# A two-layer masked-attention kernel: the spread of the row maximum moves behind the value product, row ends are spaced out, score pairs move into the change of layers, and the last block ends tile by tile

## The chip, the cores and the metric

The kernel runs on one NeuronCore of a Trainium2 chip. The metric is the device time of one execution in microseconds; the smaller, the better. Engines are called TensorE (PE in the profile; PEld are its weight loads), VectorE (DVE), ScalarE (ACT), GpSimd (POOL) and SyncE (SP, which only issues DMAs here).

## The reference

Two layers of masked attention over 4096 rows of width 256, each followed by a residual sum and a layer norm:

```python
# layer 0; lQ, gQ, es, eV come from masked_x; lK, lV from x; gK, gV from the mean of x
local_scores = jnp.where(adj_matrix, lQ @ lK.T * scale, -1000000000.0)
max_score = jnp.maximum(jnp.max(local_scores, axis=1, keepdims=True), jnp.maximum(global_scores, es))
le, ge, ee = exp(local_scores - max_score), exp(global_scores - max_score), exp(es - max_score)
denom = sum(le) + ge + ee
res = le / denom @ lV + ge / denom * gV + ee / denom * eV
x = _layernorm(x + jnp.maximum(res, masked_x))
# layer 1; q, k, v are products of the new x; the mask is the adjacency transposed
scores = jnp.where(adjacency.T, q @ k.T, NEG)
attn = jnp.where(mask, softmax(scores, axis=1), 0.0)
x = _layernorm(x + attn @ v)
```

## The kernel before

**Tiling.** A layer has 8 blocks of 512 queries and 32 key chunks of 128, taken two at a time: 16 pairs a block, so 128 pairs a layer and 256 in all, numbered g. Block b of the text runs from 0 to 15; blocks 8 to 15 are layer 1. Every fp32 operand of a product is split into a high and a low fp32r half, and a product is three matmuls (high x high, high x low, low x high). Scores of a pair are 12 matmuls of 512 columns into two PSUM banks (L583, from `scores`); the value product of a pair is 24 matmuls (L741 to L743: 2 chunks x 4 query tiles x 3) that add into `acc`, one PSUM bank for each of the 4 query tiles.

**Order.** The order is written out by hand: each engine has a program of its own that calls `step(t)` for t from -20 to 267, and semaphores tie them together. In step t TensorE makes the value product of pair t and then the scores of pair t + 20 (LEAD); the scores wait in 20 SBUF slots. VectorE adds the mask to the scores (`mask_scores`, L1020), keeps a running maximum (`running_max`, L1034), and subtracts the maximum from pair t + 2 (`shift_scores`, L1063). ScalarE builds the mask (`mask_pair`), takes the exponential of pair t + 2 in place (`exp_pair`, L863) and copies it as high half (`probs_high`, L816). POOL subtracts to make the low half (`probs_low`, L543). The value product of pair g waits for that low half and for the values, which a DMA brings into `vring`, a ring of 3. `probs_hi` is a ring of 3 too: the high half of pair g waits for the value product of g - 3.

**The maximum of a block.** When the block's last scores are in, `max_transposes` (L718, four transposes) brings the running maximum into rows at step 16b - 3, behind the value product; `set_max` on VectorE reduces it (L1041), raises it to a floor in layer 1 (L1048) or to other scores in layer 0, and spreads it by a copy into `max_rows` (L1051). `max_broadcast` (L724, four transposes) puts that back into PSUM at the start of step 16b - 2, ahead of its value product. `shift_scores` of the block's first pair (step 16b - 2) waits for it, and reads it from PSUM for all 16 pairs.

**Row ends.** Step offsets count from the block's first pair. At offset 15 `acc_rows` (ScalarE, two copies, L816) takes `acc` to `accs` in SBUF, between the exponential and the high half; TensorE's next block waits for it. From offset 16 on VectorE runs `epilogue(b, e)` at the end of step 16 + e: in layer 1 `row_weights` (e = 0), `add_product` (1, L1109), `row_stats` (2, L1130), `row_aggr` (3, L1135), `set_shift` (4, L1139); in layer 0 they stand at 0 to 9. Between the last two POOL's `inverse_std` adds eps and takes the power -0.5 (L548, L551), at offset 16 + 3 in layer 1 and 16 + 8 in layer 0, behind `probs_low`; ScalarE's `norm` (L887, four instructions) follows at + 4 and + 9, then SP stores the rows.

**The change of layers.** Layer 1's keys and values are made of layer 0's rows. Key blocks 0 to 4 are transposed in steps 96 to 104, 5 at 107, 6 at 122 (L608, from `key_products`), and 7 after step 127, when block 7's rows are normed. Scores 140 and 141 are made at steps 124 and 125 (LATE), the six of BETWEEN (142 to 147) after step 127, in a stretch that also makes the 16 value pairs of layer 1: TensorE multiplies, ScalarE and VectorE write the halves into a `vring` place (`values_high`, `values_low`), SP stores it (L408), and the place is free when the store has landed. TensorE's 3 score banks are filled in one order for all of these (`Banks`): a bank is taken again when VectorE has emptied it.

**The end.** From step 236 on there are no scores left. The last block ends as every other: `acc_rows` copies all four tiles, VectorE, POOL and ScalarE do the row ends, and one DMA stores 512 rows.

## Time and profile before

| | us |
|---|---|
| median of 3 executions (lowest, highest) | 1701.74 (1701.28, 1702.88) |
| profiled execution | 1702.86 |
| its span | 1701.1 |
| TensorE matmul busy | 1634.8 (96%) |
| TensorE weight loads busy | 1471.5 (87%) |
| VectorE busy | 1193.2 (70%) |
| ScalarE busy | 898.2 (53%) |
| POOL busy | 666.6 (39%) |
| chain that ended last, share of TensorE | 83% |

Busy times are sums of an engine's instructions over the span; matmuls are pipelined, so that two of them overlap, and a busy TensorE isn't one at its peak. "The chain that ended last" follows the last instruction back to what released it, step by step. In a view of instructions a bracket such as [2.35 <-POOL probs_lo L543] means that the engine was idle for 2.35 us before it, until that instruction let it go.

### The profile page before, as it was taken

Reading aid. Unit: us, or ns where it says so; the run is one execution under the profiler, and the core shown is the slowest. Engines: PE = TensorE matmul, PEld = TensorE weight load, DVE = VectorE, ACT = ScalarE, POOL = GpSimd, SP = SyncE. Lnnn points to the kernel's source line nnn. Section 1 sums busy time; section 2 is a strip of 40 time slices with the busy share of each in tenths; the row PEclk is TensorE's granted clock in tenths of the full one; section 3 lists DMA queues with packets and bytes.
Section 4 is the critical chain, followed back from the end, with each engine's and each line's share of the span. In section 5 each row is a group of like instructions: output and inputs, shape, how many; then the busy total and the mean of one; then the engine's idle time right before and its main releaser. Section 6 shows DMA issues by size and latency. Waiting matters only on the chain.

```text
span 1701.1 us, 25810 instructions
## 1 busy us (share of the span) xinstructions
PE 1634.8 (96%) x10372; PEld 1471.5 (87%) x10372; DVE 1193.2 (70%) x1614; ACT 898.2 (53%) x993; POOL 666.6 (39%) x308
## 2 busy tenths in 40 slices
PE   7999999999999999999999899999999999999976
PEld 5888889898988989888889788988889898988976
DVE  4777677687777868777775676767676676767672
ACT  3335465555555555555554455655555554655554
POOL 4004344343434434343442143434344343434455
PEclk9999999999999999999999999999999999999988
DMA  9345435444543544553445533433344343433333
GB/s 258 117 132 155 128 114 154 134 137 144 148 132 119 150 142 137 168 155 118 137 131 195 187 116 118 125 118 114 118 132 128 118 124 119 129 118 121 125 121 128
DMA packets 179431, 232.31 MB, mean 137 GB/s; under 512 B 74992, under 2 KB 137840, under 8 KB 179312
## 3 DMA queue, kind: packets, MB, share of 16 engines
q1 hardware_dynamic: 179312, 230.66, 44.3%
q8 instruction: 82, 1.34, 0.3%
q14 instruction: 37, 0.30, 0.1%
HBM read 183.37 MB, written 30.47 MB: 126 GB/s over the span
## 4 chain that ended last, share of the span: by engine, by line
PE 83%; DVE 9%; ACT 3%; issue 2%; POOL 1%; DMA 1%; SPq 0%; POOLq 0%; ACTq 0%; DVEq 0%
PE ps_s L583 43%; PE ps_acc L741 13%; PE ps_acc L743 13%; PE ps_acc L742 13%; DVE max_rows L1051 2%; DVE slots L1063 1%; ACT slots L863 1%; DVE slots L1020 1%; POOL probs_lo L543 1%; ACT probs_hi L816 1%; DVE run L1034 1%; DVE row_max L1041 1%; DVE accs L1109 1%; PE ps_s L724 1%; DVE keys_lo L966 1%
## 5 line engine op out<-in xcount | busy, mean ns | idle before, releaser
L543 POOL TENSOR_TENSOR probs_lo<-slots,probs_hi 128x1024 fp32r<-128x1024 f32 x256 | 629.3, 2459 | 978.5 <-ACT probs_hi L816 978.4
L583 PE MATMUL ps_s<-q_split,keys_hi 128*128 128x512 f32 x2048 | 642.9, 395 | 8.1 <-DVE keys_lo L966 3.1
L863 ACT ACTIVATE slots<-slots 128x1024 f32<-128x1024 f32 x256 | 271.6, 1061 | 618.4 <-DVE slots L1063 618.3
L741 PE MATMUL ps_acc<-vring,probs_hi 128*128 128x258 f32 x2048 | 585.8, 286 | 9.7 <-POOL probs_lo L543 8.2
L743 PE MATMUL ps_acc<-vring,probs_lo 128*128 128x258 f32 x2048 | 581.8, 284 | 0.0
L742 PE MATMUL ps_acc<-vring,probs_hi 128*128 128x256 f32 x2048 | 579.9, 283 | 0.0
L1020 DVE TENSOR_TENSOR slots<-ps_s,mask 128x512 f32<-128x512 f32 x512 | 349.2, 689 | 308.0 <-PE ps_s L583 302.5
L583 PEld LDWEIGHTS ps_s<-q_split,keys_hi 128*128 128x128 f32 x2048 | 366.3, 188 | 85.7 <-DVE q_split L966 10.2
L741 PEld LDWEIGHTS ps_acc<-vring,probs_hi 128*128 128x128 f32 x2048 | 388.4, 190 | 20.0 <-issue 11.4
L583 PE MATMUL ps_s<-q_split,keys_lo 128*128 128x512 f32 x1024 | 403.1, 394 | 0.0
L742 PEld LDWEIGHTS ps_acc<-vring,probs_hi 128*128 128x128 f32 x2048 | 392.1, 191 | 9.9
L743 PEld LDWEIGHTS ps_acc<-vring,probs_lo 128*128 128x128 f32 x2048 | 390.6, 191 | 0.0
L1063 DVE TENSOR_TENSOR slots<-slots,ps_s 128x1024 f32<-128x1024 f32 x256 | 308.8, 1210 | 1.2 <-PE ps_s L724 1.2
L816 ACT ACTIVATE probs_hi<-slots 128x1024 fp32r<-128x1024 f32 x256 | 271.5, 1061 | 14.2 <-PE ps_acc L743 6.7
L1034 DVE TENSOR_TENSOR run<-run,slots 128x1024 f32<-128x1024 f32 x224 | 276.9, 1236 | 1.1
L816 ACT ACTIVATE mask<-adj 128x1024 bf16<-128x1024 uint8 x256 | 266.9, 1043 | 5.0 <-DVE slots L1020 4.9
L583 PEld LDWEIGHTS ps_s<-q_split,keys_lo 128*128 128x128 f32 x1024 | 192.3, 188 | 43.7
L966 DVE TENSOR_TENSOR q_split<-ps_s,q_split 128x512 fp32r<-128x512 f32 x48 | 30.9, 686 | 60.9 <-ACT q_split L816 60.9
L583 PE MATMUL ps_s<-w_v,keys_hi 128*128 128x256 f32 x256 | 48.9, 290 | 1.3 <-DVE vring L966 1.2
L887 ACT ACTIVATE accs<-accs,shift,rstd 128x256 f32<-128x256 f32 x64 | 33.2, 590 | 26.4 <-DVE shift L1139 26.4
L816 ACT ACTIVATE vring<-ps_s 128x512 fp32r<-128x512 f32 x32 | 19.2, 599 | 52.8 <-PE ps_s L583 41.2
L583 PEld LDWEIGHTS ps_s<-w_v,keys_hi 128*128 128x128 f32 x256 | 40.9, 194 | 4.2 <-DVE vring L966 2.1
(109 smaller groups left out, 709.9 us busy)
## 6 DMA issues: line engine op xcount, KB each, us to landing
vring<-v_kept SPq DMA_DIRECT2D x256, 514.0 KB, 3.5
v_kept<-vring SPq DMA_DIRECT2D x32, 514.0 KB, 3.7
adj<-in_adj_dram SPq DMA_DIRECT2D x64, 256.0 KB, 3.9
rows_max<-in_L_gnn_masked_x_dram SPq DMA_DIRECT2D x16, 512.0 KB, 5.5
xslab<-in_x_dram SPq DMA_DIRECT2D x8, 512.0 KB, 8.5
e_kept<-ebuf SPq DMA_DIRECT2D x8, 512.0 KB, 3.6
ebuf<-e_kept SPq DMA_DIRECT2D x8, 512.0 KB, 4.7
x_rows<-accs SPq DMA_DIRECT2D x8, 512.0 KB, 4.5
```

The costliest lines, as they stand in the source:

```text
L543: nc.gpsimd.tensor_tensor(probs_lo[:, g % SLOTS], pair_slot(g), f32(probs_hi[:, g % RING]), ALU.subtract).then_inc(p_lo, 1)
L583: last = nc.tensor.matmul(dst, lhs(i, h), rhs(j, h), start=n == 0, stop=n == len(terms) - 1)
L741: nc.tensor.matmul(acc[:, j, 0:W], hi, v[:, 0:W], start=first, stop=False, skip_group_check=True)
L742: nc.tensor.matmul(acc[:, j, 0:D], hi, v[:, W:ROW], start=False, stop=False, skip_group_check=True)
L743: last = nc.tensor.matmul(acc[:, j, 0:W], lo, v[:, 0:W], start=False, stop=final, skip_group_check=True)
L816: return nc.scalar.activation(dst, src, ACT.Copy, **kw)
L863: nc.scalar.activation(pair_slot(g), pair_slot(g), ACT.Exp).then_inc(exped, 1)
L966: return nc.vector.tensor_tensor(dst, src, f32(hi_half), ALU.subtract)
L1020: nc.vector.tensor_tensor(slots[:, g % SLOTS, par * QB:(par + 1) * QB], bank(n), mask[:, g % 2, par], ALU.add).then_inc(bank_done, 1)
L1034: nc.vector.tensor_tensor(run[:], before, pair_slot(g), ALU.max).then_inc(run_step, 1)
L1051: nc.vector.tensor_copy(max_rows[:], spread).then_inc(max_set, 1)
L1063: nc.vector.tensor_tensor(s, s, by, ALU.subtract).then_inc(shifted, 1)
```

## The change

It moves work; the arithmetic stays, but for the floor of layer 1's maximum, which goes into the first running maximum of each block.

- `max_broadcast` stands behind the value product of its step. The last block's transposes and broadcast come one step earlier (236 and 237), and `shift_scores` of pair 239 moves to step 236 with them.
- VectorE does the running maximum ahead of the shift where the shift is that of a block's first pair.
- `acc_rows` stands behind `probs_high`. Row ends are spaced out: in layer 1 `epilogue` stands at 1, 2, 3, 4 and 6, `inverse_std` at 5 and ahead of `probs_low`, `norm` at 7, the store at 8; in layer 0 `set_shift` at 10, `inverse_std` at 9, `norm` at 11, the store at 12. Key blocks 5 and 6 move to steps 109 and 125.
- Scores 140 and 141 leave steps 124 and 125 and stand behind the value pairs 5 and 8 of the change of layers; the order behind them is shifted, with value pair 12 behind key block 7.
- The last value product goes tile by tile; each tile has its own semaphore, its own row ends on VectorE (reading `acc` in PSUM), POOL's power for it, a norm on VectorE and a store.

```diff
-LATE = {STEPS - 4: STEPS + 12, STEPS - 3: STEPS + 13}
-BETWEEN = range(STEPS + 14, STEPS + LEAD)
+BETWEEN = range(STEPS + 12, STEPS + LEAD)
...
-    return {STEPS - 21: (1, 5), STEPS - 6: (1, 6)}.get(step)
+    return {STEPS - 19: (1, 5), STEPS - 3: (1, 6)}.get(step)
...
+def joined_at(step):
+    b = block_at(step, -3)
+    if step == TOTAL - LEAD:
+        return 2 * BLOCKS - 1
+    return b if b not in (BLOCKS, 2 * BLOCKS - 1) else None
+
+def broadcast_at(step):
+    b = block_at(step, -2)
+    if step == TOTAL - LEAD + 1:
+        return 2 * BLOCKS - 1
+    return b if b not in (BLOCKS, 2 * BLOCKS - 1) else None
...
         def _(sp):
+            for j in range(QT):
+                sp.wait_ge(tile_out, j + 1)
+                first = (BLOCKS - 1) * QB + j * P
+                sp.dma_start(out[first:first + P, :], accs[:, j, 0:D]).then_inc(out_rows, 16)
...
         def _(pool):
+            def inverse_std_of(j):
+                b = 2 * BLOCKS - 1
+                pool.wait_ge(aggr_set, QT * b + j + 1)
+                nc.gpsimd.tensor_tensor(var_eps[:, j:j + 1], mean_var[:, j, 1:2], eps[:, 0:1], ALU.add).then_inc(var_set, 1)
+                pool.wait_ge(var_set, b + 1 + j)
+                if j == 0:
+                    pool.wait_ge(normed, b)
+                nc.gpsimd.tensor_tensor(rstd[:, j:j + 1], var_eps[:, j:j + 1], minus_half[:, 0:1], ALU.pow).then_inc(rstd_set, 1)
...
             def step(t):
+                b = block_at(t, PAIRS + 9)
+                if b is not None and b < BLOCKS - 1:
+                    inverse_std(b)
+                b = block_at(t, PAIRS + 5)
+                if b is not None and BLOCKS <= b < 2 * BLOCKS - 1:
+                    inverse_std(b)
                 if shifted_at(t) is not None:
                     probs_low(shifted_at(t))
...
         def _(pe):
+                if g < TOTAL - 1:
+                    for par in range(2):
+                        for j in range(QT):
+                            last = tile_product(j, par)
+                    last.then_inc(pv_mm, 1)
+                else:
                     for j in range(QT):
+                        tile_product(j, 0)
+                        tile_product(j, 1).then_inc(tile_mm, 1)
...
             def step(t):
-                b = block_at(t, -2)
-                if b is not None and b != BLOCKS:
-                    max_broadcast(b)
                 if t >= 0:
                     values_product(t)
+                if broadcast_at(t) is not None:
+                    max_broadcast(broadcast_at(t))
...
-            for i in range(13):
+            for i in range(12):
                 value_products(1, i)
+                if i in (5, 8):
+                    scores(BETWEEN[i // 8])
             key_products(1, BLOCKS - 1)
+            value_products(1, 12)
             value_products(1, 13)
-            scores(BETWEEN[0])
-            scores(BETWEEN[1])
+            scores(BETWEEN[2])
+            scores(BETWEEN[3])
             value_products(1, 14)
             value_products(1, 15)
-            scores(BETWEEN[2])
+            scores(BETWEEN[4])
             max_transposes(BLOCKS)
-            scores(BETWEEN[3])
+            scores(BETWEEN[5])
             max_broadcast(BLOCKS)
-            scores(BETWEEN[4])
-            scores(BETWEEN[5])
+            scores(BETWEEN[6])
+            scores(BETWEEN[7])
...
         def _(act):
                 if g is not None:
                     exp_pair(g)
+                    probs_high(g)
                 b = block_at(t, PAIRS - 1)
-                if b is not None:
+                if b is not None and b < 2 * BLOCKS - 1:
                     acc_rows(b)
-                if g is not None:
-                    probs_high(g)
...
+            mask_pair(BETWEEN[0])
+            mask_pair(BETWEEN[1])
+            for i in range(12):
                 values_high(1, i)
             norm(BLOCKS - 1)
             keys_high(1, BLOCKS - 1)
+            values_high(1, 12)
...
         def _(dve):
+            def last_rows_of(j):
+                b = 2 * BLOCKS - 1
+                dve.wait_ge(tile_mm, j + 1)
+                nc.vector.tensor_scalar(den[:, 0, j:j + 1], acc[:, j, D:D + 1], TINY, None, ALU.max).then_inc(tile_den, 1)
...
+                nc.vector.reciprocal(rden[:, j:j + 1], den[:, 0, j:j + 1]).then_inc(tile_den, 1)
...
+                nc.vector.scalar_tensor_tensor(out=accs[:, j, 0:D], in0=acc[:, j, 0:D], scalar=rden[:, j:j + 1],
+                                               in1=tile_of(rows_max, j), op0=ALU.mult, op1=ALU.add).then_inc(tile_den, 1)
...
+                nc.vector.bn_stats(stats[:, j], accs[:, j, 0:D]).then_inc(stats_set, 1)
...
+                nc.vector.bn_aggr(mean_var[:, j], stats[:, j]).then_inc(aggr_set, 1)
+
+            def last_norm_of(j):
+                dve.wait_ge(rstd_set, 2 * BLOCKS + j)
+                nc.vector.tensor_scalar(accs[:, j, 0:D], accs[:, j, 0:D], mean_var[:, j, 0:1], rstd[:, j:j + 1],
+                                        ALU.subtract, ALU.mult).then_inc(tile_out, 1)
...
             def step(t):
                 s, p = scored_at(t - 1), shifted_at(t)
+                max_first = s is not None and (s % PAIRS == PAIRS - 1 or p is not None and p % PAIRS == 0)
                 if s is not None:
                     mask_scores(s)
-                    if s % PAIRS == PAIRS - 1:
+                    if max_first:
                         running_max(s)
-                if p is not None:
+                if p is not None and t != TOTAL - LEAD + 1:
                     shift_scores(p)
-                if s is not None and s % PAIRS < PAIRS - 1:
+                if t == TOTAL - LEAD:
+                    shift_scores(p + 1)
+                if s is not None and not max_first:
                     running_max(s)
...
+            for j in range(QT):
+                last_rows_of(j)
+                if j:
+                    last_norm_of(j - 1)
+            last_norm_of(QT - 1)
```

## Rows read from the trace of the kernel before

**Rows 1.** Stages: window, length, busy (count) per engine, clock, DMA share, GB/s.

```profile
core 0: us, PE busy (x) PEld busy (x) DVE busy (x) ACT busy (x) POOL busy (x), PEclk, DMA share, GB/s
...
1000.00:1600.00 600.00, 595.23 (x3758) 536.61 (x3758) 413.10 (x524) 333.95 (x352) 253.39 (x114) 1.00 0.40 122
1600.00:1702.00 102.00, 77.41 (x567) 75.00 (x565) 51.67 (x63) 48.87 (x54) 52.87 (x25) 0.89 0.38 124
```

**Rows 2.** TensorE's waits: who waited for whom, total us, times, longest.

```profile
PE ps_s L724 <- DVE max_rows L1051: 15.1, 14, 4.9
```

**Rows 3.** The chain around block 14's maximum: start, us, what.

```profile
1332.95 2.75 PE ps_s L583 x12
...
1338.59 0.45 PE ps_s L718 x4
...
1339.99 2.52 DVE max_rows L1051
...
1342.56 0.66 PE ps_s L724 x4
```

**Rows 4.** The page's costliest groups: busy us, mean ns of one, then idle before.

```profile
L543 POOL TENSOR_TENSOR probs_lo<-slots,probs_hi 128x1024 fp32r<-128x1024 f32 x256 | 629.3, 2459 | 978.5 <-ACT probs_hi L816 978.4
...
L863 ACT ACTIVATE slots<-slots 128x1024 f32<-128x1024 f32 x256 | 271.6, 1061 | 618.4 <-DVE slots L1063 618.3
...
L1034 DVE TENSOR_TENSOR run<-run,slots 128x1024 f32<-128x1024 f32 x224 | 276.9, 1236 | 1.1
```

**Rows 5.** The view of line 1063: duration ns min/median/max, first and last start.

```profile
L1063 DVE TENSOR_TENSOR slots<-slots,ps_s x256: 1180/1210/1222, 127.4 to 1663.4; 128x1024 f32<-128x1024 f32 x128
```

**Rows 6.** Windows of the last block's steps, columns as in rows 1.

```profile
1650.00:1652.20 2.20, 2.20 (x12) 2.20 (x12) 0.14 (x1) 0.34 (x1) 2.12 (x4) 0.52 0.00 0
1668.00:1680.00 12.00, 12.00 (x102) 12.00 (x101) 0.00 (x0) 8.04 (x8) 10.02 (x5) 1.00 0.60 188
```

**Rows 7.** TensorE in order of time, last steps: start, us, instruction, idle before.

```profile
1612.63 0.28 PE L741 MATMUL ps_acc<-vring,probs_hi 128*128 128x258 f32 x1
...
1623.90 1.11 PE L724 MATMUL ps_s<-ident,max_rows 128*128 128x128 f32 x4 [4.92 <-DVE max_rows L1051]
...
1648.46 0.36 PE L741 MATMUL ps_acc<-vring,probs_hi 128*128 128x258 f32 x1 [2.65 <-POOL probs_lo L543]
...
1661.18 0.36 PE L741 MATMUL ps_acc<-vring,probs_hi 128*128 128x258 f32 x1 [2.35 <-POOL probs_lo L543]
```

**Rows 8.** TensorE in order of time, the first value product.

```profile
133.41 0.35 PE L741 MATMUL ps_acc<-vring,probs_hi 128*128 128x258 f32 x1 [0.69 <-issue]
```

**Rows 9.** TensorE in order of time, around the change of layers.

```profile
893.01 1.09 PE L608 MATMUL ps_s<-ident,accs 128*128 128x128 f32 x8 [2.54 <-ACT accs L887]
...
944.20 1.97 PE L608 MATMUL ps_s<-ident,accs 128*128 128x128 f32 x8 [4.56 <-ACT accs L887]
...
984.45 0.35 PE L741 MATMUL ps_acc<-vring,probs_hi 128*128 128x258 f32 x1 [1.53 <-POOL probs_lo L543]
```

**Rows 10.** The chain around the change of layers, columns as in rows 3.

```profile
894.10 4.50 PE ps_s L583 x12
...
929.45 3.62 DMA v_kept<-vring
```

**Rows 11.** ScalarE, VectorE and POOL in order of time, the last block's row ends.

```profile
1688.94 1.09 ACT L816 ACTIVATE accs<-ps_acc 128x516 f32<-128x516 f32 x2 [7.55 <-PE ps_acc L743]
...
1690.48 1.67 DVE L1109 SCALAR_TENSOR_TENSOR accs<-accs,rden,rows_max 128x256 f32<-128x256 f32 x4
...
1694.37 1.01 POOL L551 TENSOR_TENSOR rstd<-var_eps,minus_half 128x4 f32<-128x4 f32 x1
...
1695.61 2.08 ACT L887 ACTIVATE accs<-accs,shift,rstd 128x256 f32<-128x256 f32 x4 [5.57 <-DVE shift L1139]
```

**Rows 12.** POOL in order of time, the low halves of pairs 238 and 239.

```profile
1618.90 4.65 POOL L543 TENSOR_TENSOR probs_lo<-slots,probs_hi 128x1024 fp32r<-128x1024 f32 x2 [5.25 <-ACT probs_hi L816]
```

**Rows 13.** VectorE in order of time, block 14's row ends.

```profile
1634.95 7.61 DVE L1109 SCALAR_TENSOR_TENSOR accs<-accs,rden,rows_max 128x256 f32<-128x256 f32 x4
...
1652.06 2.37 DVE L1139 SCALAR_TENSOR_TENSOR shift<-mean_var,rstd 128x4 f32<-128x4 f32 x1 [4.54 <-POOL rstd L551]
```

More of the change, by code:

```diff
@@ L126, in __init__ @@
             if step == STEPS - 1:
[L127 removed]
+                for i in range(12):
                     self.add("values", 1, i)
+                    if i in (5, 8):
+                        self.halves("scores", BETWEEN[i // 8])
                 self.halves("keys", 1, BLOCKS - 1)
+                self.add("values", 1, 12)
                 self.add("values", 1, 13)
[L131 to L132 removed]
+                self.halves("scores", BETWEEN[2])
+                self.halves("scores", BETWEEN[3])
                 self.add("values", 1, 14)
                 self.add("values", 1, 15)
[L135 removed]
+                for g in BETWEEN[4:]:
                     self.halves("scores", g)
@@ L732, in values_product, with tile_product @@
                     pe.wait_ge(mean_set, 5)
-                for par in range(2):
+                def tile_product(j, par):
                     first, final = i == 0 and par == 0, i == PAIRS - 1 and par == 1
                     v = vring[:, ring, par * ROW:(par + 1) * ROW]
-                    for j in range(QT):
-                        if first and j % 2 == 0:
-                            wait_past(pe, acc_out, 2 * b - 1 + j // 2)
-                        part = slice(par * QB + j * P, par * QB + (j + 1) * P)
-                        hi, lo = probs_hi[:, ring, part], probs_lo[:, g % SLOTS, part]
-                        nc.tensor.matmul(acc[:, j, 0:W], hi, v[:, 0:W], start=first, stop=False, skip_group_check=True)
-                        nc.tensor.matmul(acc[:, j, 0:D], hi, v[:, W:ROW], start=False, stop=False, skip_group_check=True)
-                        last = nc.tensor.matmul(acc[:, j, 0:W], lo, v[:, 0:W], start=False, stop=final,
-                                                skip_group_check=True)
@@ L745, in values_product @@
-                last.then_inc(pv_mm, 1)
+                    if first and j % 2 == 0:
+                        wait_past(pe, acc_out, 2 * b - 1 + j // 2)
+                    part = slice(par * QB + j * P, par * QB + (j + 1) * P)
+                    hi, lo = probs_hi[:, ring, part], probs_lo[:, g % SLOTS, part]
+                    nc.tensor.matmul(acc[:, j, 0:W], hi, v[:, 0:W], start=first, stop=False, skip_group_check=True)
+                    nc.tensor.matmul(acc[:, j, 0:D], hi, v[:, W:ROW], start=False, stop=False, skip_group_check=True)
@@ L762, in step @@
                     query_products(queries_at(t))
-                b = block_at(t, -3)
-                if b is not None and b != BLOCKS:
-                    max_transposes(b)
+                if joined_at(t) is not None:
+                    max_transposes(joined_at(t))
                 if scored_at(t) is not None:
@@ L1185, in step @@
-                if b is not None and b != BLOCKS:
-                    set_max(b)
+                if joined_at(t) is not None:
+                    set_max(joined_at(t))
                 if keys_at(t):
@@ L1198, in step @@
                     b = block_at(t, PAIRS + e)
-                    if b is not None and b != BLOCKS - 1:
+                    if b is not None and b not in (BLOCKS - 1, 2 * BLOCKS - 1):
                         epilogue(b, e)
```

125 lines of the change are left out of this document (68 added, 57 removed).

## The prediction

> **What bounds the kernel now.** Start with the stages [rows 1]. In 600 us of the second layer's blocks TensorE is busy for 595.2, so in the loops there is only its waiting to win; the last 102 us leave it idle for 24.6, at a granted clock of 0.89. The second view, TensorE's waits [rows 2], names the loops' idle time: 15.1 us in 14 waits ahead of L724, the transposes of the spread maximum, the longest 4.9 us. The third is the chain through one such place [rows 3]: transposes 0.45, the spread copy of 2.52 us, then L724. The other engines do a pair in little time [rows 4]: exponential 1.06 (the high half, as wide, counts the same), running maximum 1.24, POOL's low half 2.46 us; the shift takes 1.21 [rows 5]. TensorE's own part of a pair is 24 value matmuls, at the high clock 12.00/102 = 0.118 us each, so 2.8 to 2.9 us, at the low one 2.20/12 = 0.18 each [rows 6], and the scores with 2.75 us [rows 3].
>
> **Part 1: the spread behind the value product.** Before, TensorE finishes the scores, waits for the copy and only then multiplies values. L724's transposes take 0.66 us after such a wait, those of L718, which wait for nothing, 0.45 [rows 3]. The wait is 0.77 us in most: 15.1 less the long 4.92 [rows 7] is 10.2 over 13 waits. With a 2.9 us value product between, the copy has ended 2.1 us before TensorE asks for it. Gain 0.77 + 0.21 = 0.98 us at 13 boundaries, **-12.7 us**. What hides the later transposes is the slack of the next block's first probabilities: they start about 2 us later, and shift 1.21, exponential and high half 1.06 each and low half 2.46 are with hand-overs 6 us, while TensorE has scores, a value product and scores to do, 2.75 + 2.9 + 2.75 = 8.4 us. So 2.4 us are left; beyond them each us costs one. The running maximum ahead of the shift (1.24 us) uses time in which VectorE would wait for the transposes. Only at the very first block no value product precedes: TensorE already waits 0.69 us for the first low half [rows 8], and the running maximum ahead of the shift adds its pitch, **+1.1 us**. The floor folded into the first running maximum saves one small instruction off the path: nothing. `acc_rows` behind `probs_high` starts up to 1.06 us later; TensorE needs its first half (0.6) one score pair, 2.75 us, after its value product: about 0.5 us are left over, and if that cover is gone it costs at most 1.06 us a block.
>
> **Part 2: the change of layers.** Before, key block 6 is transposed at step 122 and TensorE waits 2.54 us for its row ends [rows 9]; behind the wait 12 query matmuls take 4.50 us where 12 score matmuls as wide take 2.75 [rows 3, 10]. With the norm two steps later but the keys three steps later (step 125), three value products (8.7 us) cover it: 2.54 + 1.75 + 0.2 on the transposes = 4.5 us. The two score pairs of steps 124 and 125 move behind value products 5 and 8. That wins nothing in itself: 5.5 us of work fill a stretch paced by something else, the ring of three staging buffers: high and low half about 0.6 each (half of the widths in rows 4), a store of 3.62 us [rows 10], so some 5.3 us with hand-overs per three products, against 4.3 of matmuls, and VectorE's row ends in between. I followed the new order by hand. ScalarE now makes two masks (about 1 us each) ahead of the first high half, which pushes the ring back by 2 us; the key transposes of block 7 still wait for their norm, which stands behind the twelfth high half, about 2.8 instead of 4.56 us [rows 9], and a low clock follows as before. The last scores find their masks ready, and VectorE enters the layer some 3 us less behind, so that the 1.53 us wait at 984 [rows 9] should go. Together 6.8 + 1.5: **-8.3 us**, of which the 4.5 are firm. Bounds: -3 (masks and pairs eat the ring's slack) and -12 (its waits vanish).
>
> **Part 3: the last block's steps.** The last scores end at 1612.6 and 20 value products are left: 20 x 2.9 = 58 us, 59 with two sets of transposes. They end at 1688.9 [rows 7, 11]: 17 us of loss. These are waits of 4.92, 2.65 and 2.35 us [rows 7], each with some 15 matmuls at half clock behind it (0.18 against 0.118, with the start 1.3 to 1.9 us [rows 6]), and small ones. In the new order the last transposes stand one step earlier, and TensorE waits only for the low half of pair 238, the first of the two that POOL begins at 1618.90 [rows 12]: until 1621.4, where it now waits until 1623.9; its own work ends at 1619.4, so 2.0 in place of 4.92 us. Whether the spread copy meets POOL there moves this by 0.4. The 2.65 us wait comes from `add_product`: four instructions, 7.61 us [rows 13] where 1.67 is usual [rows 11], because POOL was running when they began. The new order puts ScalarE's copy of the accumulators behind the high half, so POOL's next low half begins two ScalarE instructions (2.1 us) after that copy, and `add_product` one shift and two small instructions (1.6 us) after it: VectorE comes first by 0.5 us. The 2.35 us wait comes from `set_shift`, which waits 4.54 us for POOL's power and then takes 2.37 itself [rows 13]; it now has two more shifts ahead of it. By hand the products end 14 us earlier; I take off 1.4 for one slow stretch: **-12.6 us**. Bounds: -5.5 (one full stall stays, and smaller ones) and -14.
>
> The lock is where a page bears on this. Trace first: `add_product`, which reads SBUF only, took 7.61 us with POOL running [rows 13]; the shift, which reads PSUM and SBUF, never took over 1.22 us [rows 5]. The Trainium skill, page "SBUF — State Buffer", section "Who interferes with whom", says that a VectorE instruction with two SBUF inputs and a GpSimd one that reads SBUF exclude each other, and that "Issue order, not op shape, decides who blocks". By that rule, the trace agrees, the 0.5 us lead is all that protects that term.
>
> **Part 4: the end, tile by tile.** From the end of TensorE's work to the end of the span are 1701.1 - 1688.94 = 12.16 us [rows 11]: copies 1.1, row ends on VectorE until about 1694.1, POOL's power to 1695.4, shift, norm to 1697.7, and 3.4 for the store. Now each tile costs VectorE about 1.5 us: a quarter of the 3.6 from 1690.5 to 1694.1, plus 0.4 for two small instructions that each tile repeats, plus hand-overs. The first tile is ready 3 x 0.72 = 2.2 us before the last (six matmuls each), so tile 3 is through 4.7 us after TensorE, then the power 1.35, the norm 0.4, the store 3.4: 9.9. **-2.2 us**. No row shows the tile norm on VectorE: nearest are a quarter of the shift, 0.3, and of ScalarE's norm, 0.52 [rows 5, 11]; I take 0.4. Bounds: 0 if it meets POOL's power (1.01 us [rows 11]) at two tiles, -3.2 if it never does and hand-overs are short.
>
> **Sum.** -12.7 + 1.1 - 8.3 - 12.6 - 2.2 = -34.7 us. The profiled execution took 1702.86 us, its span 1701.1 and 1.8 around it, which is 1.1 above the median; the change applies to either. 1701.74 - 34.7 = **1667.0 us**.
>
> **Rivals.** *A, the lock returns* (0.23): POOL begins first, `add_product` stretches by 5.9 us again, and the last norms meet the power. For: it happened before, and the lead is 0.5 us. Part 3 then gives -7.5, part 4 nothing: 1674. *B, the change of layers stays paced by the ring* (0.15): the two pairs add their 5.5 us there, part 2 gives -1, the sum -27.4: 1674; with A too, 1682. Against it: the ring's waits are there to be filled. *C, slower* (0.03): the later shift makes the first low half of each block late. It decides once that chain is 2.4 us later than I have it; to undo 34.7 us it must be 2.4 + 2.7 = 5.1 us later at each of 13 boundaries, and with 5.4, 0.3 more at each, the time is 1706. For: POOL and the running maximum both read SBUF only; against: that takes two whole POOL instructions in the path, and one runs per pair. *D, the wait at the boundaries only moves* (0.04): the 12.7 us are given back at the value product behind: 1680.
>
> **Chances.** The forecast as it stands has 0.55. All parts at their good ends give -12.7 + 1.1 - 12 - 14 - 3.2 = -40.8: 1661, and I go 2 us below; at the other end stands A with B, 1682. A measurement tells about 0.2%, 3.4 us, from no change: faster 0.95, same 0.02, slower 0.03.
>
> **What would show it.** Right: no wait before the spread's transposes in the loops, and a block of layer 1 about 1 us shorter; block 6's key transposes without a wait; one wait of about 2 us in the last 20 products; `add_product` of block 14 at 1.7 us; about 10 us from the last matmul to the end. Wrong: value products that wait for the low half at each block's start; `add_product` above 4 us; more idle time between the layers than before.

## The result

| | before | after |
|---|---|---|
| median, us (executions: lowest, highest) | 1701.51 (4: 1701.14, 1702.88) | 1676.49 (4: 1674.43, 1677.24) |
| span of the profiled execution | 1701.1 | 1674.6 |

The ratio is 0.9852, with a 95% interval of 0.9841 to 0.9864: 25.0 us less (1.5%), where 34.7 were forecast. The profile after, first the running maximum in the page's costliest groups (busy us, mean ns of one, then idle before), which answers to [rows 4]:

```profile
L1083 DVE TENSOR_TENSOR run<-run,slots 128x1024 f32<-128x1024 f32 x224 | 294.7, 1316 | 1.1
```

TensorE's busy time is 1628.3 us, 97% of the span. VectorE's running maximum has a mean of 1316 ns where it had 1236, with the same median of 1.22 us, so that some of them are stretched; experiment 1 shows one that met POOL. The windows of the two last stages, columns as in [rows 1]:

```profile
1000.00:1600.00 600.00, 599.89 (x3797) 542.85 (x3797) 413.31 (x523) 336.17 (x353) 257.92 (x115) 1.00 0.40 123
1600.00:1675.00 75.00, 60.78 (x485) 59.65 (x483) 44.84 (x62) 39.79 (x42) 48.41 (x29) 0.94 0.46 148
```

In 600 us of the second layer 0.1 us of idle time is left where 4.8 were. TensorE's waits of the changed kernel (who for whom, total us, times, longest), answering to [rows 2]:

```profile
PE ps_acc L776 <- POOL probs_lo L567: 5.7, 4, 2.1
...
PE ps_s L618 <- DVE keys_lo L1013: 5.4, 11, 2.1
...
PE ps_acc L776 <- issue: 3.7, 2, 3.0
...
PE ps_s L753 <- DVE slots L1112: 2.3, 1, 2.3
```

The 15.1 us at the spread maximum are gone; the 2.3 us at L753, the *transposes* of the maximum, are new, and so are a 3.0 and a 2.1 us wait further up. To see where the time went, the span is cut where the chain of waits shows 18 matmuls in a row, a block's 12 query products and the first scores behind them (start, us, what). The queries of block b are made at step 16b - 22, so the four cuts are steps 10, 106, 138 and 218, the queries of blocks 2, 8, 10 and 15. Before:

```profile
197.21 4.18 PE ps_s L583 x18
...
798.28 4.21 PE ps_s L583 x18
...
1032.69 4.20 PE ps_s L583 x18
...
1509.09 4.20 PE ps_s L583 x18
```

and after:

```profile
201.04 4.18 PE ps_s L618 x18
...
795.98 4.21 PE ps_s L618 x18
...
1025.28 4.20 PE ps_s L618 x18
...
1496.83 4.20 PE ps_s L618 x18
```

| stretch, us | before | after | difference | forecast |
|---|---|---|---|---|
| to block 2's queries (S1) | 197.2 | 201.0 | +3.8 | +1.1 |
| six boundaries of layer 0 (S2) | 601.1 | 594.9 | -6.1 | -5.9 |
| change of layers, with one boundary (S3) | 234.4 | 229.3 | -5.1 | -9.3 |
| five boundaries of layer 1 (S4) | 476.4 | 471.6 | -4.8 | -4.9 |
| from block 15's queries: block 14's boundary, the last block, the end (S5) | 192.0 | 177.8 | -14.2 | -15.8 |

The differences are sums of starts above: 201.04 - 197.21 and so on; the last is 1674.6 - 1496.83 against 1701.1 - 1509.09. The same stretches serve for the experiments, since they say more than a whole time: among the variants of the changed kernel S2, S4 and S5 repeat within 0.2 us where the code is alike, S1 within 1.5. S3 doesn't: the same code gave 229.0 to 231.5 (last section).

### The profile page after: what moved, and what is told of

It is laid out like the page before. It is cut to its first block, busy times and chain, and to the rows that moved or that the text cites. A ratio compares the mean times of both kernels' runs of the same rounds, so it can differ in the third digit from the quotient of the medians.

```text
span 1674.6 us, 25813 instructions
## 1 busy us (share of the span) xinstructions
PE 1628.3 (97%) x10372; PEld 1470.1 (88%) x10372; DVE 1199.1 (72%) x1615; ACT 894.9 (53%) x987; POOL 671.9 (40%) x314
## 4 chain that ended last, share of the span: by engine, by line
PE 87%; DVE 6%; ACT 3%; issue 2%; POOL 1%; DMA 1%; SPq 0%; POOLq 0%; DVEq 0%; ACTq 0%
PE ps_s L618 46%; PE ps_acc L776 13%; PE ps_acc L778 13%; PE ps_acc L777 13%; DVE slots L1112 1%; ACT slots L907 1%; DVE slots L1067 1%; POOL probs_lo L567 1%; ACT probs_hi L860 1%; DVE run L1083 1%; DVE keys_lo L1013 1%; DVE accs L1158 1%; PE ps_s L753 0%; DVE q_split L1013 0%; DMA xslab<-in_x_dram 0%
## 5 line engine op out<-in xcount | busy, mean ns | idle before, releaser
L1083 DVE TENSOR_TENSOR run<-run,slots 128x1024 f32<-128x1024 f32 x224 | 294.7, 1316 | 1.1
L860 ACT ACTIVATE q_split<-ps_s 128x512 fp32r<-128x512 f32 x48 | 26.0, 593 | 31.6 <-PE ps_s L618 31.6
```

The source lines that it names most:

```text
L860: return nc.scalar.activation(dst, src, ACT.Copy, **kw)
L1083: nc.vector.tensor_tensor(run[:], run[:], pair_slot(g), ALU.max).then_inc(run_step, 1)
```

## Experiments

Spans here are of single profiled executions; those of the kernel before beside them took 1701.3 to 1704.0 us in all.

**1. The start.** The changed kernel, in order of time, with the first maximum on VectorE ahead of the first shift:

```profile
128.73 1.21 DVE L1112 TENSOR_TENSOR slots<-slots,ps_s 128x1024 f32<-128x1024 f32 x1
...
132.19 1.22 DVE L1083 TENSOR_TENSOR run<-run,slots 128x1024 f32<-128x1024 f32 x1
...
132.21 5.77 POOL L567 TENSOR_TENSOR probs_lo<-slots,probs_hi 128x1024 fp32r<-128x1024 f32 x2 [98.09 <-ACT probs_hi L860]
...
135.73 0.36 PE L776 MATMUL ps_acc<-vring,probs_hi 128*128 128x258 f32 x1 [2.97 <-issue]
```

VectorE's second running maximum began 0.02 us ahead of POOL, and POOL's two low halves took 5.77 us where 4.9 is usual; TensorE's sequencer waits 2.97 us, against 0.69 [rows 8].

```diff
-max_first = ... or p is not None and p % PAIRS == 0)
+max_first = ... or p is not None and p % PAIRS == 0 and p > 0)
```

> The changed kernel, but at the very first block VectorE shifts before it takes the running maximum (as before the change); all other blocks keep the new order. In the changed kernel the wait ahead of the first value product is 2.97 us where it was 0.69. Theory L (order plus lock): the running maximum came first, delayed the shift by 1.1 us, and a second running maximum, started 20 ns ahead of POOL's first low half, shut POOL out for 1.2 us; the longer wait also put TensorE at the low clock. Then the wait goes back to 0.7 us and the span falls by 3.5 to 3.9 us. Rival P (pitch alone, the prediction's term): the wait falls by 1.1 us to about 1.9 and the span by 1.1.

```profile
130.09 2.41 POOL L567 TENSOR_TENSOR probs_lo<-slots,probs_hi 128x1024 fp32r<-128x1024 f32 x1 [97.60 <-ACT probs_hi L860]
...
131.20 2.39 DVE L1083 TENSOR_TENSOR run<-run,slots 128x1024 f32<-128x1024 f32 x1
...
132.60 0.36 PE L776 MATMUL ps_acc<-vring,probs_hi 128*128 128x258 f32 x1 [0.71 <-issue]
```

S1 is 196.4 (-4.6), the span 1670.4 (-4.2, 0.3 more than theory L's range). Theory L was right. The pitch of 1.1 us that I had counted is one part; the order also hands the second maximum a start ahead of POOL's first low half, and a low clock follows the wait: 0.63 granted in the 4 us behind it, 1.00 in this run. With the shift first, POOL leads and it is the maximum that is stretched (2.39 us), which nobody waits for.

**2. Key block 5 a step earlier.** The changed kernel waits at 820.87 for the low half of key block 5:

```profile
818.14 1.53 DVE L1095 TENSOR_TENSOR row_max<-row_max,dots_max 128x4 f32<-128x4 f32 x1
...
820.13 1.28 DVE L1013 TENSOR_TENSOR keys_lo<-ps_s,keys_hi 128x512 fp32r<-128x512 f32 x2
...
820.87 0.73 PE L618 MATMUL ps_s<-q_split,keys_hi 128*128 128x512 f32 x2 [2.10 <-DVE keys_lo L1013]
```

```diff
-return {STEPS - 19: (1, 5), STEPS - 3: (1, 6)}.get(step)
+return {STEPS - 20: (1, 5), STEPS - 3: (1, 6)}.get(step)
```

> The changed kernel, but key block 5 stands at step 108 instead of 109. In the changed kernel TensorE waits 2.10 us at 820.9 for the key block's low halves. Theory: step 109 is also that of block 7's maximum, so VectorE takes the low halves only behind the reduction and the spread copy; one step earlier the wait falls to 0.2 us as in the kernel before, span -1.9 to -2.1 us. Rival: VectorE is late there for other reasons (the spaced row ends), the wait stays above 1 us, span within 1 us.

The wait stayed, 2.15 us at 814.88. A step earlier it is the high half that is late: VectorE is idle for 2.70 us until ScalarE has made it, ScalarE makes it behind an exponential, and that one waits for a shift that stands behind the block's last running maximum (1.24 us) and the step that joins its halves (0.69). S3 is 232.3, the span 1677.8, 3.2 more. The theory was wrong; the rival had the wait right and not the time.

**3. The queries of block 9 earlier**, at step 116, to take them out of the way of the last shifts of layer 0:

```diff
 def queries_at(step):
+    if step in (STEPS - 12, STEPS - 6):
+        return BLOCKS + 1 if step == STEPS - 12 else None
     return block_at(step, -22) or None
```

> The changed kernel, but the query products of block 9 stand at step 116 instead of 122. In the changed kernel VectorE sits idle for 7.73 us at step 122, behind the low halves of these queries, and the shift of pair 125 comes behind them; TensorE then waits 2.12 us for the low half of pair 125. Theory Q (this order on VectorE is why the 4.5 us forecast for steps 120 to 127 came out as 0.4): the 2.12 us wait and its slow stretch go, span -2.5 to -4 us. Rival R (POOL bounds these steps: 8 low halves of 2.4 us and the power, with the wait only moving): a wait of 1 to 2 us shows at another pair of these steps, span 0 to -1 us.

The 2.12 us wait at 899.87 is gone, but one of 0.50 us (891.97) and one of 2.15 us for a value load (907.07) stand in its place. S3 is 231.5, the upper end of what the old order gives: nothing won. The rival was right that the wait only moves.

**4. `add_product` of block 14 ahead of the shift.** In the changed kernel POOL's three low halves (7.53 us in all) begin at 1619.05, ahead of `add_product`:

```profile
1616.97 1.45 DVE L1131 TENSOR_SCALAR den<-accs 128x4 f32<-128x4 f32 x1 [2.25 <-ACT accs L860]
...
1619.05 7.53 POOL L567 TENSOR_TENSOR probs_lo<-slots,probs_hi 128x1024 fp32r<-128x1024 f32 x3 [0.66 <-ACT probs_hi L860]
...
1619.81 7.45 DVE L1158 SCALAR_TENSOR_TENSOR accs<-accs,rden,rows_max 128x256 f32<-128x256 f32 x4
...
1633.17 0.36 PE L776 MATMUL ps_acc<-vring,probs_hi 128*128 128x258 f32 x1 [1.88 <-POOL probs_lo L567]
```

```diff
+if t == TOTAL - 14:
+    epilogue(2 * BLOCKS - 2, 2)
 if p is not None and t != TOTAL - LEAD + 1:
     shift_scores(p)
```

> The changed kernel, but in step 242 VectorE runs add_product of block 14 ahead of the shift of pair 244. In the changed kernel add_product took 7.45 us for its four instructions, since POOL had begun the low half of pair 242 0.76 us before. Theory L (issue order decides): now the first of the four starts at 1618.7, 0.35 us ahead of POOL's low half, the four take 1.7 us together, POOL's low half waits for them about 1.2 us, and the 1.88 us wait at 1633 goes: span -2 to -4 us. Rival: POOL gets in between two of the four, add_product still takes over 4 us and the shift behind it comes later than now: span +0 to +2 us.

```profile
1620.19 6.04 DVE L1158 SCALAR_TENSOR_TENSOR accs<-accs,rden,rows_max 128x256 f32<-128x256 f32 x4
...
1620.59 4.96 POOL L567 TENSOR_TENSOR probs_lo<-slots,probs_hi 128x1024 fp32r<-128x1024 f32 x2 [0.67 <-ACT probs_hi L860]
```

Begun 0.4 us ahead of POOL, the four instructions still took 6.04 us: POOL got its turn between two of them. The wait behind was 2.23 us, S5 177.6. The rival was right; the theory that a lead protects all four was wrong.

**5. Key block 5 at step 107**, as before the change, with block 5's row ends unspaced to be in time, and the edit of 1:

```diff
-return {STEPS - 19: (1, 5), STEPS - 3: (1, 6)}.get(step)
+return {STEPS - 21: (1, 5), STEPS - 3: (1, 6)}.get(step)
```

> The changed kernel with the first block's shift ahead of the running maximum (as in e1_start) and, new, key block 5 at step 107 as before the change, for which block 5's row ends are unspaced (power at offset 16 + 8, set_shift at 9, norm at 9). At steps 108 and 109 VectorE took the key's low halves 2.1 us late, at 108 behind the block's last running maxima, at 109 behind the reduction and the spread copy. Theory: at 107 neither stands ahead, the wait ahead of L618 falls from 2.1 to 0.2 us, and the span is 1.9 to 3.4 us under that of e1_start (1670.4), the larger if the slow stretch went too. Rival: the wait comes from VectorE's load in these steps whatever the place, and stays above 1 us; span within 1 us of 1670.4.

The wait at the place is 0.16 us (802.06), 2.0 less; S3 is 229.1 against 229.6 in the first experiment, the span 1669.4. That the wait comes of the step is shown; the 1.9 to 3.4 us that I expected of its going are not, the span fell by 1.0. Most of the 2 us was lost again behind the next wait of 2.12 us (892.84 here, 895.35 in the first experiment): the granted clock of the 12 us around and behind it was 0.87 here and 1.00 there.

**6. The tile end alone**, on the kernel before: the last value product tile by tile, with the row ends on VectorE, one power and one store for each tile, as in the diff of the change.

> The kernel before with the tile-by-tile end alone (last value product by tiles, row ends, power, norm and store for each tile). The prediction's term was -2.2 us: 9.9 us from the last matmul to the end of the span, in place of 12.16. The changed kernel's trace shows about 8.0: POOL's power takes 0.55 us on one column where 1.01 was counted, and the store about 2.1 us where 3.4 was. If that is the end's own doing and nothing earlier feeds it: 8.0 here too, span about -4.1 us. If part of it belongs to the other changes: 9 to 10, span -2 to -3 us.

Span 1694.6. The last matmul ends 8.0 us ahead of the end of the span, against 12.16: -4.1, the end's own doing. S5 is 186.5, 5.5 less; the other 1.4 are matmuls near 1670, at a granted clock of 1.00 here and 0.93 before, behind a wait that is nearly the same (2.31 and 2.35 us).

**7. The spread alone**, on the kernel before:

```diff
-b = block_at(t, -2)
-if b is not None and b != BLOCKS:
-    max_broadcast(b)
 if t >= 0:
     values_product(t)
+b = block_at(t, -2)
+if b is not None and b != BLOCKS:
+    max_broadcast(b)
```

> The kernel before with one edit: the spread's transposes stand behind the value product of their step, for every block; the running maximum keeps its place behind the shift, and no step is moved. The prediction's term (part 1): 0.98 us at each of 13 boundaries, -12.7 us, and no wait in its place; the first value product as early as before, since VectorE's order there is the old one. In the last block pair 238's value product now fills the 4.92 us wait, another -2 to -3.5 us. Span -14.5 to -16.5 us in all. Rival D (the wait only moves, or the running maximum must go first for it to work): waits for a low half at each block's start, under 6 us gained in the loops.

Span 1684.6, -16.5. S1 is 197.2, S2 595.0, S3 234.6, S4 471.6, S5 186.2. This one edit makes all of the gain in the loops and 5.8 us in the last block, and it costs nothing at the start. VectorE's order is the old one here, so the running maximum ahead of the shift gains nothing in the loops. Not all is as expected, though: S5 fell by more than the term and the 3.5 us allow, and S3, which has one boundary, did not fall. There the norm of block 7 kept TensorE waiting longer, 6.72 us where it was 4.56:

```profile
938.88 1.97 PE L608 MATMUL ps_s<-ident,accs 128*128 128x128 f32 x8 [6.72 <-ACT accs L887]
```

**8. The changed kernel with the old change of layers:** scores 140 and 141 back at steps 124 and 125, the old order behind them, key block 6 at step 124 (at 125 it can't stand, scores 140 read it).

> The changed kernel with the score pairs back where they were (140 and 141 at steps 124 and 125, six pairs in the change of layers in their old order), and key block 6 at step 124, since the scores of pair 140 need it. All else as in the changed kernel. Theory F (the filling is what part 2 gained): without it 5.5 us of scores are paid for outside the ring's waits, span +4 to +6 us. Theory G (the two pairs also covered the late shift of pair 125; what filling wins at one place is lost at the other): the 2.12 us wait ahead of pair 125 is gone here with its slow stretch, the change of layers is about 2 to 3 us longer than in the changed kernel, and the span is +1 to +3 us.

```profile
898.99 1.09 PE L642 MATMUL ps_s<-ident,accs 128*128 128x128 f32 x8 [1.56 <-ACT accs L927]
...
903.78 1.22 PE L617 MATMUL ps_s<-q_split,keys_hi 128*128 128x512 f32 x2 [3.69 <-DVE keys_lo L1005]
...
946.42 1.97 PE L642 MATMUL ps_s<-ident,accs 128*128 128x128 f32 x8 [5.65 <-ACT accs L927]
```

S3 is 239.5, 10.2 more than after and 5.1 more than before the change; neither theory had more than 6. The waits for the norm and for the key's low half come back together. The chain shows where the value products of layer 1 begin, before, after and here:

```profile
918.58 2.88 PE ps_s L583 x24
...
911.20 4.32 PE ps_s L618 x36
...
920.00 2.88 PE ps_s L617 x24
```

| S3 in two, us | before | after | here |
|---|---|---|---|
| block 8's queries to the value products | 120.3 | 115.2 | 124.4 |
| value products to block 10's queries | 114.1 | 114.1 | 115.1 |

The 2.12 us wait ahead of pair 125 is gone, as theory G had it. Of the 10.2 us, 5.5 are the two score pairs, which stand in the first part here, 3.7 are what the waits around key block 6 cost that part beyond the one that is gone, and 1.0 is the second part.

**9. The last maximum inside value products.** `max_transposes` three quarters into product 237, `max_broadcast` three quarters into 238:

```diff
 last = tile_product(j, par)
+if (par, j) == (1, 1) and g == TOTAL - LEAD + 1:
+    max_transposes(2 * BLOCKS - 1)
+elif (par, j) == (1, 1) and g == TOTAL - LEAD + 2:
+    max_broadcast(2 * BLOCKS - 1)
```

> The changed kernel, with the last block's four maximum transposes put three quarters into the value product of pair 237 (changed kernel: at the end of step 236) and its broadcast three quarters into the product of pair 238 (changed kernel: behind product 237). Theory T: the 2.27 us wait at the transposes is a cost of its own; by 1604.6 both shifts are done, so at the new place nothing is waited for, and the value products behind it keep the high clock. The block's first low half (pair 240) still ends no earlier than about 1614.8 us, 1.2 us earlier than now, because its shift follows the broadcast; so TensorE waits there some 2 us (now 0.78 us for ScalarE's copy). From the transposes to the end of the span the kernel gets 1.2 to 1.8 us shorter. Rival U: nothing waits behind it, and all 2.27 us plus the slow stretch come back: 3 to 3.5 us shorter, with no wait over 1 us at pair 240. Rival V: the time is set later, by POOL's chain at pair 244: no change (within 0.4 us).

```profile
1605.06 0.63 PE L753 MATMUL ps_s<-ident,run_one 128*128 128x128 f32 x4
...
1608.54 0.52 PE L776 MATMUL ps_acc<-vring,probs_hi 128*128 128x258 f32 x1 [2.13 <-POOL probs_lo L567]
...
1612.29 0.60 PE L759 MATMUL ps_s<-ident,max_rows 128*128 128x128 f32 x4
...
1619.00 0.55 PE L776 MATMUL ps_acc<-vring,probs_hi 128*128 128x258 f32 x1 [2.50 <-ACT accs L864]
```

The transposes wait for nothing, and TensorE waits 2.13 us for the low half of pair 238 instead, and 2.50 us (0.78 after) ahead of pair 240, since the broadcast is 2.8 us later. The waits of 1.88 and 0.86 us further on are gone, and S5 is 177.8, unchanged. Theory T had the wait at pair 240 right and the time wrong. Rival V gave the right time, but not the reason: TensorE doesn't wait at pair 244 any more, the waits stand earlier.

**10. Row ends of layer 1 at their old steps:**

```diff
-if e == 1:
+if e == 0:
     row_weights(b)
-elif e == 2:
+elif e == 1:
     add_product(b)
 ...
-elif e == 6:
+elif e == 4:
     set_shift(b)
```

with the power (offset 3, behind the low half), the norm (4) and the store (5) to match.

> The changed kernel, with the row ends of the second layer's blocks at their old steps (weights, product, statistics and shift at the block's end plus 0 to 4, power behind the low half at plus 3, norm at plus 4; high half still ahead of the copy of the accumulators; tile end kept). Theory S: the spacing pays only where VectorE has no slack, in the last block's steps; add_product of block 14 then stands one step earlier and meets the same POOL low halves (about 6 to 7.5 us either way), set_shift two steps earlier, with 4 us of waiting for POOL's power and one of TensorE's waits about 1.5 us longer. Loops of the second layer unchanged within 0.5 us; from the last block's start to the end of the span 1.5 to 3 us longer. Rival N: the row ends are off the path in both places: the tail within 0.5 us of the changed kernel's 177.8. Rival P: spacing costs time in the loops: the second layer's blocks get shorter by more than 0.1 us each.

```profile
1630.39 0.36 PE L776 MATMUL ps_acc<-vring,probs_hi 128*128 128x258 f32 x1 [2.58 <-POOL probs_lo L567]
...
1643.08 0.36 PE L776 MATMUL ps_acc<-vring,probs_hi 128*128 128x258 f32 x1 [2.31 <-POOL probs_lo L567]
```

S4 is 471.6, S5 180.1 (+2.3). Two waits of 2.58 and 2.31 us stand where 1.88 and 0.86 stood. Theory S was right in the time (`add_product` took 5.32 us, less than it said): the spacing pays in the last block alone.

**11. Block 14's row ends from PSUM.** VectorE divides and adds straight from `acc`; ScalarE's copy is left out:

```diff
+def rows_from_acc(b):
+    dve.wait_ge(pv_mm, PAIRS * (b + 1))
+    ...
+    nc.vector.tensor_scalar(den[:, 0], acc[:, :, D], TINY, None, ALU.max)
+    nc.vector.reciprocal(rden[:], den[:, 0])
+    for j in range(QT):
+        ins = nc.vector.scalar_tensor_tensor(out=accs[:, j, 0:D], in0=acc[:, j, 0:D], ...)
+        if j % 2:
+            ins.then_inc(acc_out, 1)
```

> The changed kernel, with the row ends of block 14 taken by VectorE straight from the accumulators in PSUM (weights, then the product of four tiles, in one go at step 241) in place of ScalarE's copy to SBUF and add_product from SBUF. Theory L: the 7.45 us of add_product come from its two SBUF inputs, which exclude it from running beside POOL's low halves; with one input in PSUM it takes 1.7 to 2.0 us as the tiles at the end do (0.43 to 0.48 each). The first value product of block 15 waits 0.5 to 1 us longer than its present 0.78 us, because the four tiles come from one engine; the waits of 1.88 and 0.86 us further on are gone; in all the stretch from the last block's queries to the end of the span is 1.5 to 3 us shorter than the changed kernel's 177.8 us. Rival M: the instructions are slow beside POOL wherever their inputs lie: four of them still take over 4 us, the first product of block 15 waits 3 us or more, and the stretch is 2 to 4 us longer. Rival Q: the lock is gone, but POOL's own row of low halves sets the time: the waits move, and the stretch is within 0.7 us of 177.8.

```profile
1615.94 7.16 POOL L570 TENSOR_TENSOR probs_lo<-slots,probs_hi 128x1024 fp32r<-128x1024 f32 x3 [3.09 <-ACT probs_hi L863]
...
1618.23 0.16 DVE L1235 TENSOR_SCALAR den<-ps_acc 128x4 f32<-128x4 f32 x1 [1.16 <-PE ps_acc L781]
...
1618.64 1.66 DVE L1240 SCALAR_TENSOR_TENSOR accs<-ps_acc,rden,rows_max 128x256 f32<-128x256 f32 x4
...
1619.66 0.36 PE L779 MATMUL ps_acc<-vring,probs_hi 128*128 128x258 f32 x1 [1.47 <-DVE accs L1240]
```

1.66 us for the four, in the middle of POOL's three low halves. S5 is 175.2, 2.6 less; behind the 1.47 us wait no other is left before the end of the products. Theory L was right. The 2.6 us are for all of the edit, the missing copy and the earlier step with it; what the inputs do is shown by the 1.66 us.

**12. Together:** the edits of 1, 5 and 11 in the changed kernel.

> The changed kernel with three edits that paid in their own runs: the first block's shift ahead of the running maximum (3.7 to 4.2 us), key block 5 at step 107 with block 5's row ends unspaced (1.0 us, of which 2.0 at the wait, the rest given back), and the row ends of block 14 taken from PSUM (2.6 us). Theory L: the three lie at different places, so they add up: 7.3 to 7.8 us off the changed kernel's 1676.5 us, 1668.7 to 1669.2 us, with no wait over 1 us at the first value product, none at key block 5, and add_product of block 14 at 1.7 us. Rival R: an earlier start or a shorter stretch brings the later ring waits and low-clock stretches back, as at the change of layers before: 1671 to 1673 us, with the loss visible as a low clock behind a wait of some 2 us.

1669.57 us, the median of 5 (1667.62 to 1670.27); against the kernel before the ratio is 0.9805, 95% interval 0.9792 to 0.9818, so it is 6.9 us below the changed kernel's median. S1 is 197.4, S3 228.6, S5 175.2. The first product waits 0.70 us and `add_product` takes what it took in 11; the time lies 0.4 us above theory L's range, and S1 is 1.5 us longer than in 5, as much as it differs by in code that is alike.

## Why the prediction was right, and where not

**The boundaries: right.** 0.98 us at 13 places was the term; S2 gives 6.13/6 = 1.02, S4 4.85/5 = 0.97 each. No wait is left, and no low half became late: the 2.4 us of slack held. Experiment 7 shows that it is this edit, and by itself, at the eleven boundaries of S2 and S4. The other two can't be read by themselves; at the one in S3 the same edit alone won nothing.

**The first block: undersized.** "The running maximum ahead of the shift adds its pitch, +1.1": it added 3.8. What was missing is that VectorE, a pitch later, meets POOL's first low half from ahead, not from behind (experiment 1), and the low clock behind the longer wait. I had named a meeting of the two in rival C, for the loops, and not here. Since experiment 7 has the loops' gain without this order, its 3.8 us bought nothing.

**The change of layers: the failed term.** "Of which the 4.5 are firm" was the step: -4.1 came in place of -8.3. The 2.54 us wait of key block 6 went as forecast, but I had covered it against its own inputs only. Before, TensorE stood still at that very step, and VectorE caught up. With the wait gone, and with it score pair 140, which stood ahead of value product 125, the shift of pair 125 stands on VectorE behind the low half of block 9's queries, and TensorE waits for what comes of it (experiment 3: with the queries out of the way this wait goes, and others come). How much each of the two had covered no run separates.

```profile
899.87 0.36 PE L776 MATMUL ps_acc<-vring,probs_hi 128*128 128x258 f32 x1 [2.12 <-POOL probs_lo L567]
...
940.45 1.09 PE L643 MATMUL ps_s<-ident,accs 128*128 128x128 f32 x8 [2.65 <-ACT accs L931]
```

Key block 5's 2.1 us wait (experiments 2 and 5) was overlooked in the same way: I had set the move of its key products at nothing and checked it against the norm, not against the queue of VectorE at its new step. The table in experiment 8 gives the size: up to the value products the changed kernel is 5.1 us shorter, of which 5.5 are score pairs that moved away and 1.0 was the boundary's forecast. So of the firm 4.5 nothing came; that part got about 1.4 us longer. The two waits of 2.1 us and the low clock behind the second are most of the 5.9 us between them. The rest of part 2 was better than forecast: 2.65 us for block 7's norm (forecast 2.8, before 4.56), the wait at 984 gone, and behind the start of the value products 5.5 us more work in the same 114.1 us, where 3.8 us were forecast (four other runs of the same code took 1.2 to 1.8 us more there, at a low clock behind the norm). The table is what shows that filling the stretch saves time; the 10.2 us of experiment 8 are not its price, since key block 6 moved too.

**The last steps: right in sum, wrong in their steps.** S5 without block 14's boundary gave -13.2 against -14.8; a shortfall of 3.4 us in the waits and 1.9 us too little at the end (below) partly cancel, which is luck. I had TensorE wait once for 2.0 us for the low half of pair 238, in place of 4.92. It waits once, for 2.27 us, but for the transposes: they write the PSUM that the old block's last shifts read, and both shifts were brought to step 236.

```profile
1604.68 1.08 PE L753 MATMUL ps_s<-ident,run_one 128*128 128x128 f32 x4 [2.27 <-DVE slots L1112]
```

Experiment 9 takes that wait away and finds the forecast one, 2.13 us, behind it. `add_product` did not get its 1.7 us: "VectorE comes first by 0.5 us" failed. The lead went to the small `row_weights` ahead of it, which took 1.45 us while an earlier low half still ran on POOL, and a lead doesn't protect it (experiment 4). That is rival A's mechanism; its price was 5.1 us there, and it cost 2.6 (experiment 11), since the spaced row ends took the other stall down to 0.86 us (experiment 10: 2.3 us).

**The end: undersized.** Forecast 9.9 us behind the last matmul, measured 8.0, so -4.1 in place of -2.2.

```profile
1667.86 4.97 SPq L548 DMA_DIRECT2D out_dram<-accs  x4
...
1667.96 0.55 POOL L584 TENSOR_TENSOR rstd<-var_eps,minus_half 128x1 f32<-128x1 f32 x1
...
1672.06 0.42 DVE L1242 TENSOR_SCALAR accs<-accs,mean_var,rstd 128x256 f32<-128x256 f32 x1 [0.70 <-POOL rstd L584]
```

A power of one column takes 0.55 us where four columns took 1.01 [rows 11], and the last tile's store 1674.6 - 1672.48 = 2.1 us where that of 512 rows took 3.4. The tile norm, taken as 0.4 from far rows, is 0.38 to 0.42.

So the range of 1659 to 1682 us held, and the likeliest value was 9.5 us too low; 1676.5 lies nearer to the 1674 of rivals A and B. By the spans the miss is 8.2: 2.7 at the start, 4.2 between the layers, 3.4 in the last block's waits, less 1.9 at the end and 0.2 at the boundaries. The other 1.3 us lie between single executions and their medians. Rival C is out, and D but for the one boundary of experiment 7; A's mechanism is there, at half its price. B is out by its mechanism: the two pairs cost nothing in the ring's stretch, what is missing is lost ahead of it.

## What to carry to other kernels

When an instruction is moved to another step, look at what stands on each in-order queue at its *new* place, at what the wait that it removes had covered, and at who still reads the tile that it writes, not only at whether its inputs are ready: key block 5, key block 6 and the transposes missed one of these each. Price each reordering by itself: the running maximum ahead of the shift cost 3.8 us and gained nothing. VectorE work that must run beside POOL is best fed from PSUM; a lead of some tenths of a microsecond protects one instruction at most. Fill a stretch that is paced by a staging ring with matmuls that wait for nothing else: here 5.5 us of them went in for nothing.

## What the runs showed of the hardware

- VectorE and POOL shut each other out instruction by instruction: four SBUF-only instructions, 1.67 us together when undisturbed [rows 11], took 6.04 us with VectorE 0.4 us ahead, and 7.45 us with POOL ahead; with one input in PSUM 1.66 us, inside POOL's 7.16. The Trainium skill, page "SBUF — State Buffer", section "Who interferes with whom", says that issue order decides who blocks. The trace agrees for a single instruction (experiment 1, both ways) and shows that it does not carry over to the next of a series.
- Size is no protection: a `tensor_scalar` of 128x4 with its input in SBUF took 1.45 us beside POOL and 0.16 at its other places, the same from PSUM beside POOL 0.16 (experiments 4 and 11).
- The clock behind a wait is not the same each time. Six runs have the same code in the change of layers (after, 1, 4, 9, 10, 11), and each has the same three waits there: 2.1 us at key block 5, 2.1 at pair 125, 2.65 for block 7's norm. The windows around and behind the three, columns as in [rows 1], after the change:

```profile
820.00:824.00 4.00, 3.13 (x20) 2.88 (x21) 3.41 (x7) 0.00 (x0) 0.00 (x0) 1.00 0.03 10
...
898.00:910.00 12.00, 10.13 (x72) 10.16 (x73) 1.29 (x2) 6.36 (x9) 6.48 (x3) 0.86 0.77 261
...
925.00:945.00 20.00, 17.12 (x123) 15.54 (x123) 14.25 (x27) 7.78 (x15) 1.21 (x2) 1.00 0.69 246
```

and in experiment 4:

```profile
820.00:824.00 4.00, 3.83 (x17) 3.52 (x18) 3.23 (x5) 0.00 (x0) 0.00 (x0) 0.70 0.01 2
...
898.00:910.00 12.00, 9.81 (x80) 9.40 (x80) 1.48 (x3) 7.19 (x11) 7.14 (x3) 1.00 0.80 275
...
925.00:945.00 20.00, 16.50 (x110) 15.51 (x111) 13.61 (x25) 7.33 (x13) 1.20 (x2) 0.91 0.65 227
```

The granted clock is full behind the first and the third wait in the one run, and behind the second alone in the other. Against after, the stretch with the first wait, from block 8's queries to pair 125, is 1.5 us longer in experiment 4, the next, from there to the value products, 1.2 shorter, and that from block 7's key transposes to block 10's queries 1.5 longer. With 0.3 us between these that is the 2.2 us of difference in S3 (229.3 and 231.5). In the six runs the clock was low behind the first wait in two (4, 11), behind the second in two (after, 9) and behind the third in four (1, 4, 10, 11). So a single execution can't price an edit of 1 us in that stretch. What decides it stays open: no run here tells.
